# A graph network on one core: the own-row products made in the first node stage, and the second node stage run with its mixing two groups behind

### What is the reference?

```python
h = relu(layernorm(x))
m = concat(h[dst], h[src], edge_attr @ W_ee + b_ee) @ W_pre + b_pre
deg = max(cnt, 1); mean, mx, mn = segment mean, max, min of m by dst (0 without an edge)
std = sqrt(relu(segment_mean(m * m) - mean * mean) + EPS)
agg = concat(mean, mx, mn, std); s_log = log(deg + 1)
scaled = concat(agg, agg * (s_log / avg_log), agg * (avg_log / s_log))
x = x + (concat(h, scaled) @ W_post + b_post) @ W_lin + b_lin
h = relu(layernorm(x))          # and on into the second layer
```

### What does the change do?

The stage n0 multiplies each turned tile once by 384 columns instead of 128: the products for the edge's source, for the node as destination, and for the node's own part of the output. One ScalarE copy takes all three out of PSUM, GpSimd adds two biases, and the two own products go to a table that takes the place of h. The product banks in PSUM are no longer doubled. The counters of the one-hot rows become 16-bit. The stage n1 loads the two products; its turn of h, its own product and its own part of the projection are gone. The aggregates are turned for a group before the projection of the group behind it, mixing runs two groups behind instead of one and in halves, and normalising three behind.

```diff
-        h0_tab = dram("h0_tab", (NPAD, D))
+        own_tab = dram("own_tab", (GROUPS, P, 2 * ROWS))
...
-        w_a, w_b = R.sb("w_a", [P, D]), R.sb("w_b", [P, D])
+        w_in = R.sb("w_in", [P, 3, D])
...
-            iota_p = S.sb("iota_p", [P, P])
-            iota_q = S.sb("iota_q", [P, TILES])
+            iota_p = S.sb("iota_p", [P, P], U16)
+            iota_q = S.sb("iota_q", [P, TILES], U16)
...
-            ps = [S.ps(f"ps{i}", [P, 512]) for i in range(6)]
+            banks = S.ps("banks", [P, 6 * 512])
+            ps = [banks[:, i * 512:(i + 1) * 512] for i in range(6)]
...
+                parts = N0.sb("parts", [P, 2, 3, TPG, D])
...
+                count, prods = ps[0], banks[:, 2 * 512:6 * 512].rearrange("p (k w) -> p k w", w=512)
+                pt = [ps[1], N0.ps("pt1", [P, 512])]
...
+                        def store_own(g, u, r):
+                            ready(sp, biased, g)
+                            sp.dma_start(own_rows_of(g), parts[:, u, 1:3].rearrange("p q k d -> p (q k d)"))\
+                                .then_inc(own_out[u], 16)
+
+                        pipeline(sp, (0, load), (4, store_own))
...
+                        def add_biases(g, u, r):
+                            ready(pool, b_there, g)
+                            pool.tensor_tensor(parts[:, u, 1], parts[:, u, 1], row_bc(c_pre[:, :]), ALU.add)
+                            pool.tensor_tensor(parts[:, u, 2], parts[:, u, 2], row_bc(c_post[:, :]), ALU.add)\
+                                .then_inc(biased, 1)
+
+                        pipeline(pool, add_biases)
...
-                            drained(act, h_out, u, r)
...
+                            drained(act, own_out, u, r)
+                            act.copy(parts[:, u].rearrange("p q k d -> p k q d"),
+                                     prods[:, :, 0:3 * D].rearrange("p k (q d) -> p k q d", d=D)).then_inc(b_there, 1)
...
-                        pipeline(act, (1, relu), (1, store_h), (3, take_b), (3, store_b), (0, root))
...
+                        pipeline(act, (1, relu), (3, take_b), (3, store_b), (0, root))
...
-                            freed(pe, b_there, g)
+                            passed(pe, b_there, g)
                             for k in range(TPG):
-                                ins = pe.matmul(pb[u][:, k * D:(k + 1) * D], ht[:, u, k * P:(k + 1) * P], w_b[:, :],
-                                                start=True, stop=True)
...
+                                ins = pe.matmul(prods[:, k, 0:3 * D], ht[:, u, k * P:(k + 1) * P],
+                                                w_in[:, :, :].rearrange("p q n -> p (q n)"), start=True, stop=True)
...
-            aggt = S.sb("aggt", [P, 4, ROWS])
+            aggt = S.sb("aggt", [P, 2, 4, ROWS])
...
-            pt, pa = S.ps("pt", [P, ROWS]), S.ps("pa", [P, ROWS])
-            pq = [S.ps(f"pq{i}", [P, ROWS]) for i in range(2)]
+            pq = [S.ps(f"pq{i}", [P, ROWS]) for i in range(4)]
             py = [S.ps(f"py{k}", [P, 3 * D]) for k in range(TPG)]
...
-                    def add_bias(g, u, r):
+                    def add_own(g, u, r):
                         landed(pool, x_in, u, r)
                         pool.sem_inc(sent, 1)
-                        freed(pool, mix1, g)
+                        landed(pool, own_in, u, r)
                         pool.sem_inc(sent, 1)
-                        pool.tensor_tensor(xc[:, u], x[:, u], row_bc(c_post[:, :]), ALU.add).then_inc(xc_there, 1)
-
-                    unrolled(gather, add_bias)
+                        freed(pool, mix1, g, 2)
+                        pool.sem_inc(sent, 1)
+                        pool.tensor_tensor(xc[:, u], x[:, u], own[:, u, 1], ALU.add).then_inc(xc_there, 1)
+
+                    unrolled(gather, add_own)
...
-                        freed(sp, turned, g)
-                        sp.dma_start(h0[:, u, :, :], rows_of(h0_tab, g)).then_inc(h_in[u], 16)
+                        freed(sp, a_masked, g)
+                        sp.dma_start(own[:, u].rearrange("p q k d -> p (q k d)"), own_rows_of(g)).then_inc(own_in[u], 16)
...
-                    def turn_h0(g, u, r):
-                        landed(pe, h_in, u, r)
-                        passed(pe, h0t_there, g)
-                        turn(pe, pt, h0[:, u], turned)
-
-                    def times_a(g, u, r):
-                        ready(pe, h0t_there, g)
-                        passed(pe, a_biased, g)
-                        for k in range(TPG):
-                            ins = pe.matmul(pa[:, k * D:(k + 1) * D], h0t[:, u, k * P:(k + 1) * P], w_a[:, :],
-                                            start=True, stop=True)
-                        ins.then_inc(a_prod, 1)
-
                     def turn_agg(g, u, r):
                         for q in range(4):
                             if q == 0:
                                 ready(pe, shifted, g)
                             if q == 3:
                                 ready(pe, std_there, g)
-
-                            if q < 2:
-                                if not (isinstance(g, int) and g == 0):
-                                    pe.wait_ge(q_taken, g * 4 - 1 + q)
-                            else:
-                                pe.wait_ge(q_taken, g * 4 + q - 1)
-                            turn(pe, pq[q % 2], agg[:, u, :, q * D:(q + 1) * D], q_turned)
+                            if not (isinstance(g, int) and g == 0):
+                                pe.wait_ge(q_taken, g * 4 - 3 + q)
+                            turn(pe, pq[q], agg[:, u, :, q * D:(q + 1) * D], q_turned)
 
                     def project(g, u, r):
                         ready(pe, q_taken, g, 4)
                         for k in range(TPG):
-                            if k == 0:
-                                passed(pe, x1_there, g)
+                            if k % 2 == 0 and not (isinstance(g, int) and g == 0):
+                                pe.wait_ge(x1_there, g * 2 - 1 + k // 2)
                             for q in range(4):
-                                pe.matmul(py[k][:, :], aggt[:, q, k * P:(k + 1) * P],
-                                          w_agg[:, q, :, :].rearrange("p j n -> p (j n)"), start=(q == 0), stop=False,
-                                          skip_group_check=True)
-                            ins = pe.matmul(py[k][:, 0:D], h0t[:, u, k * P:(k + 1) * P], w_self[:, :],
-                                            start=False, stop=True, skip_group_check=True)
-                        ins.then_inc(prod, 1)
-
-                    def front(g, u, r):
-                        turn_h0(g, u, r)
-                        times_a(g, u, r)
-
-                    pipeline(pe, (1, turn_agg), (0, front), (1, project))
+                                ins = pe.matmul(py[k][:, :], aggt[:, u, q, k * P:(k + 1) * P],
+                                                w_agg[:, q, :, :].rearrange("p j n -> p (j n)"), start=(q == 0),
+                                                stop=(q == 3))
+                            if k % 2 == 1:
+                                ins.then_inc(prod, 1)
+
+                    pipeline(pe, (0, turn_agg), (1, project))
...
-                        ready(v, a_prod, g)
+                        landed(v, own_in, u, r)
                         passed(v, shifted, g)
-                        v.tensor_tensor(am[:, :, :], pa[:, :].rearrange("p (k d) -> p k d", k=TPG), row_bc(c_pre[:, :]),
-                                        ALU.add).then_inc(a_biased, 1)
+                        v.tensor_tensor(am[:, :, :], own[:, u, 0], scalars(g, S_HAS), ALU.mult).then_inc(a_masked, 1)
                         landed(v, got, u, r, 16 * TPG)
                         v.tensor_tensor(mean[:, :, :], A[:, :, 0:D], scalars(g, S_INV), ALU.mult).then_inc(means, 1)
+                        passed(v, var_there, g)
...
-                        ready(v, a_biased, g)
-                        v.tensor_tensor(am[:, :, :], am[:, :, :], scalars(g, S_HAS), ALU.mult).then_inc(a_masked, 1)
...
+                        for half in range(2):
+                            ks = (2 * half, 2 * half + 1)
+                            v.wait_ge(prod, g * 2 + (half + 1))
+                            for k in ks:
+                                ins = v.scalar_tensor_tensor(out=x1[:, u, k, :], in0=py[k][:, D:2 * D],
+                                                             scalar=scalar_of(g, S_LOG, k), in1=xc[:, u, k, :],
+                                                             op0=ALU.mult, op1=ALU.add)
+                            ins.then_inc(mix1, 1)
+                            v.wait_ge(mix1, g * 2 + (half + 1))
+                            for k in ks:
+                                ins = v.scalar_tensor_tensor(out=x1[:, u, k, :], in0=py[k][:, 2 * D:3 * D],
+                                                             scalar=scalar_of(g, S_ALOG, k), in1=x1[:, u, k, :],
```

(88 more changed lines are left out.)

### What did one profiled run look like?

How to read it: one execution, slowest core, us unless ns; L and a number is a source line. 1 busy time by engine, 2 the same in 40 slices (tenths; PEclk the granted TensorE clock), 3 DMA queues, 4 the chain that set the end, 5 groups by cost and what they waited for, 6 DMA issues and landing times. The chain is left out here.

```text
span 7184.5 us, 112197 instructions
## 1 busy us (share of the span) xinstructions
PE 5143.1 (72%) x26059; PEld 3871.1 (54%) x26060; DVE 4640.0 (65%) x13261; ACT 2856.3 (40%) x6284; POOL 3874.2 (54%) x3845
## 2 busy tenths in 40 slices
PE   4653888899999998888577677776566367466466
PEld 2442666566666666555455544444465356355455
DVE  5985777566666666333699788886289236146269
ACT  2552656333333333444466555554122123122122
POOL 0003666333333332777566577775774577676776
PEclk8886888899999999899798888888577568578578
DMA  4554666443443433344455566666488369379379
GB/s 162 172 166 72 204 202 203 157 136 129 135 134 129 138 131 109 117 120 124 122 175 174 174 205 200 204 204 187 120 235 228 99 190 288 112 205 285 105 208 262
DMA packets 1206410, 1206.94 MB, mean 168 GB/s; under 512 B 227820, under 2 KB 910596, under 8 KB 1205985
## 3 DMA queue, kind: packets, MB, share of 16 engines
q1 hardware_dynamic: 846624, 493.13, 24.5%
q0 software_dynamic: 144512, 337.01, 17.7%
q10 hardware_dynamic: 215040, 374.17, 13.9%
HBM read 647.14 MB, written 559.12 MB: 168 GB/s over the span
## 5 line engine op out<-in xcount | busy, mean ns | idle before, releaser
L1912 PE MATMUL p_acc<-p_ring,p_hot 128*128 x6272 | 1285.5, 376 | 866.9 <-ACT p_hot L1898 783.5
L1912 PEld LDWEIGHTS p_acc<-p_ring,p_hot 128*128 128x128 f32 x6272 | 1153.0, 263 | 1000.1 <-issue 988.6
L1882 POOL DMA_INDIRECT p_ring<-z_tab,r_src_i x1176 | 1123.8, 956 | 516.4 <-issue 336.4
L1898 ACT CAST p_hot<-m_s 128x512 f32<-128x512 uint8 x784 | 481.5, 618 | 1677.2 <-POOLq L1888 1466.7
L1213 PE MATMUL n_py<-r_w_agg,n_aggt 128*128 128x384 f32 x3136 | 1077.7, 487 | 1.1 <-DVE n_x L1268 1.1
L1213 PEld LDWEIGHTS n_py<-r_w_agg,n_aggt 128*128 128x128 f32 x3136 | 567.4, 191 | 312.7 <-ACT n_aggt L1298 1.3
L1157 POOL TENSOR_TENSOR n_xc<-n_x,r_c_post 128x512 f32<-128x512 f32 x98 | 125.1, 1277 | 896.7 <-DVE n_x L1256 896.6
L425 ACT ACTIVATE n_h<-n_x,n_ln_shift,n_ln_scale 128x128 f32<-128x128 f32 x1176 | 484.1, 482 | 220.5 <-DVE n_ln_shift L418 220.5
L447 POOL DMA_INDIRECT e_rows<-b_tab,r_src_i x392 | 424.5, 1083 | 244.0 <-issue 137.7
L1359 POOL DMA_INDIRECT dn_tab<-m_dlog,r_first_i x392 | 421.6, 1076 | 177.3 <-issue 114.2
L447 POOL DMA_INDIRECT e_rows<-m_tab,r_src_i x392 | 374.6, 956 | 249.9 <-ACT e_scaled L1584 124.7
(11 more groups left out here) (308 smaller groups left out, 11324.0 us busy)
## 6 DMA issues: line engine op xcount, KB each, us to landing
e_tab<-e_res ACTq DMA_DIRECT2D x98, 1024.0 KB
e_tab<-e_res ACTq DMA_DIRECT2D x98, 776.0 KB
z_tab<-p_z SPq DMA_DIRECT2D x294, 256.0 KB
h_tab<-n_h ACTq DMA_DIRECT2D x196, 256.0 KB, 3.6
n_h<-h_tab SPq DMA_DIRECT2D x196, 256.0 KB
y_tab<-p_total SPq DMA_DIRECT2D x196, 256.0 KB
p_y<-y_tab SPq DMA_DIRECT2D x196, 256.0 KB
n_x<-in_x SPq DMA_DIRECT2D x194, 256.0 KB
```

Of the source, the lines that this page charges most:

```text
L1882: pool.indirect_dma_start(out=self.ring[:, slot * D:(slot + 1) * D], out_offset=None, in_=self.table[:, :], in_offset=bass.IndirectOffsetO ...
L1898: act.copy(self.hot[:, t % TPG, :], s8[:, t, :]).then_inc(self.hot_there, 1)
L1912: ins = pe.matmul(self.acc[:, bass.ds(node * D, D)], self.hot[:, t % TPG, k * P:(k + 1) * P], self.ring[:, bass.ds(at[s] * D, D)], start=F ...
```

### How long did it take before?

| stretch of the span, us | PE busy | DVE busy | ACT busy | POOL busy | granted clock | DMA share | GB/s |
|---|---|---|---|---|---|---|---|
| 82 to 532 (n0) | 278.81 | 413.67 | 247.23 | 0 | 0.87 | 0.52 | 169 |
| 900 to 1320 (most of e0) | 348.84 | 294.24 | 240.57 | 263.08 | 0.80 | 0.63 | 204 |
| 1320 to 2872 (n1) | 1451.82 | 996.76 | 576.41 | 511.75 | 1.00 | 0.40 | 130 |

### What happened to the run time?

Slower: a run takes 2.7% more time than it did.

The changed kernel takes 7372.92 us, the median of four runs (7353.85 to 7384.87), 1.0273 times the kernel before (95% interval 1.0254 to 1.0292). It is slower, where 7120 us and faster were forecast. One of the four runs of the kernel before taken beside it, at 7397.73 us, was a slow one, and the ratio leaves it out.

What follows compares the result with a forecast made beforehand. The prediction took a VectorE-GpSimd loop through the gather, about 15.1 us a group, to bound n1 instead of TensorE: 7165 - 65 (n1) + 20 (n0) = 7120 us, range 7000 to 7215.

Steps and rivals of the forecast that it cites:

- a loop of GpSimd's add, the next gather, its landing, and VectorE's aggregates and mixing: In n1, this loop between VectorE and GpSimd closes: 13.3 us plus landing, 14.5 to 15.8 us a group, about 15.1.
- The landing of the gather: In n1, gathers with 2 KB rows land an estimated 1.2 to 2.5 us after their issue ends.
- The low end of the range: For n1's gather landing: about 1.2 us after issue ended, read from a gather with rows of 512 bytes.
- a gain of 65 us: In n1, about 15.1 us a group instead of 15.8 saves 65 us over 98 groups.
- That TensorE's clock would take part of the gain: In n1, TensorE idles about 2 us a group, and a fallen clock can take part of that.
- The first node stage, forecast 20 us longer: In n0, one set of product banks chains matmuls to a wider copy: 4.4 to near 5 us against 4.6; 20 us added.
- The work of TensorE without the turn and the own products: In n1, about 12.3 us a group instead of 15.8; some 340 us back were TensorE still the limit.
- The prediction's strongest way to a slower kernel: In n1, gathers landing after 3.5 us and a fallen clock: 16.8 us a group, kernel about 7270 us; slower given 0.20.

### Why was the prediction wrong?

**The main cause.** In the second node stage the change moved VectorE's mixing from one group behind the aggregates to two, and left GpSimd's order of steps as it was: gather, then an add that waits for mixing, then the next gather. The add of a group waits for the mixing of the group two before it. Before, that mixing was done one round earlier; now it comes after the aggregates of the same round. With that, each gather is issued only when VectorE is nearly ready to use it, and its whole issue and landing stand in a loop of 17.8 us a group, against 15.8 us a group of TensorE before. With the add alone moved behind the next group's gather the kernel took 6828.85 us, and 12.1 us a group. So the lost lead costs 544 us, and all other parts of the change together gain some 345 us: 6828.85 us is 0.9519 times the kernel before.

**That a loop of GpSimd's add, the next gather, its landing, and VectorE's aggregates and mixing would bind the second node stage, rather than TensorE: right.** The forecast was 13.3 us a group plus the landing. Measured without the landing: 6.7 us to the end of the gather's issue, 4.2 us of aggregates and 2.4 us of mixing, 13.3 us.

**The landing of the gather, forecast at 1.2 to 2.5 us after its last issue: wrong, and the step that failed.** It was 4.5 us, in the mean of the groups too (4.53). That made a group 17.7 us long, where 15.1 were forecast and 15.8 measured before: 184 us more over 98 groups. At its start and end the stage took some 18 us less, so its loss was 166.5 us, where a gain of 65 us had been forecast.

The low end of the range was a misread row. It had been taken from a gather of 512-byte rows in the edge stage, as the time from the end of an issue at 1015.58 to a product of TensorE at 1016.80. But that issue was the first of the next group. A group's first product needs all four transfers of its own group, and the buffers hold two groups, so GpSimd starts a group's gather when TensorE is through with the group two before it. GpSimd's rows in the trace of before show this at the first of each four:

```profile
1007.71 0.94 POOL L447 DMA_INDIRECT e_rows<-b_tab,r_src_i  x1 [3.36 <-PE e_pt L1030]
1010.90 0.94 POOL L447 DMA_INDIRECT e_rows<-b_tab,r_src_i  x1 [2.25 <-issue]
1012.14 0.94 POOL L447 DMA_INDIRECT e_rows<-b_tab,r_src_i  x1 [0.30 <-issue]
1013.39 0.94 POOL L447 DMA_INDIRECT e_rows<-b_tab,r_src_i  x1 [0.30 <-issue]
...
1021.25 0.94 POOL L447 DMA_INDIRECT e_rows<-b_tab,r_src_i  x1 [1.19 <-PE e_pt L1030]
```

The group that TensorE waited for at 1016.80 was issued from 1007.71 to 1014.33, and the four issues from 1014.64 on belong to the one behind it. So the landing of 512-byte rows was 2.5 us there, not 1.2 us. That is already the high end of the range, which had been a guess upward from 1.2 us for rows of 2 KB. With rows cut from 2 KB to 512 bytes in the second node stage itself, the landing was 2.7 us on average and the kernel took 7188.82 us. So going from 512 bytes to 2 KB a row is worth 1.9 us of a group here. The loads beside the gather matter little: cut from 768 KB a group to 16 KB, with the rows at 2 KB, they left a landing of 4.2 us and a kernel of 7345.03 us.

The kernel before already showed the right size, for the same transfer, though nothing waited for it. Its last gather of a group was issued at 2021.56 and its issue ended at 2022.70. The transfer engines were busy for 3.3 to 4 us more (stretch in us; busy time and count of the engines; clock, DMA share, GB/s), and the gathers' own queue still moved packets from 2026.0 to 2026.5:

```profile
2022.70:2026.70 4.00, 4.00 (x16) 2.41 (x15) 3.40 (x6) 0.57 (x1) 0.00 (x0) 1.00 0.74 239
2026.70:2028.00 1.30, 1.30 (x7) 0.90 (x6) 0.00 (x0) 0.78 (x2) 0.00 (x0) 1.00 0.02 8
```

The Trainium skill (DMA: Bandwidth & Descriptors, on the anatomy of one DMA) gives for one transfer issued by GpSimd about 2.0 us plus its bytes at 436 GB/s. For the last transfer of a group by itself that is an estimate of 2.6 us with rows of 2 KB, and of 2.2 us with rows of 512 bytes. The traces show 4.5 and 2.7 us from the end of its issue, so the short rows come near it, and the long ones, with three more transfers of 256 KB issued in the 5 us before, do not. Here the measurement decides.

**That TensorE's clock would take part of the gain: it fell, but cost next to nothing.** Over the stage the granted clock was 0.89 instead of 1.00. In one group of the changed kernel TensorE idled 3.8 us for the aggregates, and then ran at 0.50, its lower level of 1.2 GHz. The projection that followed was still done at 2021.90, 3 us before the mixing that needs it (2024.86):

```profile
2007.00:2012.50 5.50, 5.50 (x20) 4.50 (x19) 4.64 (x21) 3.52 (x7) 2.38 (x3) 0.50 0.07 13
2021.90:2024.40 2.50, 0.00 (x1) 0.00 (x0) 2.50 (x6) 0.00 (x0) 0.00 (x0) 1.00 0.00 0
```

In the second stretch TensorE does nothing again. Over the whole stage VectorE waited for the projection 10.9 us in 4 times, 466.5 us in 98 times before. The fallen clock is a result of the wait, not the cause of the time: with the add behind the gather it was back at 0.99 with the same work on TensorE.

**The first node stage, forecast 20 us longer: right in number, by luck.** What stands ahead of the second node stage is 18.6 us longer. The chain was rightly named: one set of product banks ties 2.8 us of matmuls to a copy of 1.42 us (2.6 and 1.4 us had been estimated), and TensorE waits 69 us for the copy. But the forecast lay between 4.4 us a group at full clock, which against its 4.6 us of before would be a gain of 20 us, and 5 us at a low clock. Measured, from the first copy of the products to the last, a group took 4.66 us, against 4.50 us before, and at a clock of 0.99. So the chain was 0.26 us longer than forecast, the low clock did not come, and the two errors made up for each other.

**The work of TensorE without the turn and the own products, forecast at 12.3 us a group: right.** It shows once the loop is open, at 12.1 us, and the second node stage then takes 365.7 us less than before (1203.6 us), where some 340 us were named for this case. The 2.6 us for each eight matmuls in that sum is not the 2.75 us of the row it was read from, which would give 12.9 us.

**The prediction's strongest way to a slower kernel** was named as a landing of 3.5 us with a fallen clock, 16.8 us a group and about 7270 us. Its own terms give 7283 us: 98 us in the second node stage and 20 in the first. It was this way that the time ended, by the landing alone, which was longer still. It had been given too little chance: the 65 us of gain hung on a landing that was under 2.5 us, and no row of this transfer stood behind that.

**What stays open.** With rows of 512 bytes the landing is still 2.7 us, and nothing was taken away to see what it is made of; the stores beside the gather were in every run. The message stage ran 21.7 us shorter after, with unchanged code. Its copies ran from first to last in 534.9 us before, in 513.1 us after, and in 514.0 to 519.9 us in the three more kernels that have the change; of the kernel before there is one profile only. GpSimd's scatter there took 1020 ns a transfer instead of 1076; why, was not tried. The ratio of the runs stands for some 196 us, and the two profiled executions differ by 167.6 us: the profiled one was the fastest of its four after, 19 us under their median, and before it was itself longer (7186.24 us) than the three timed runs.

### What carries over to other kernels?

A number of groups by which one engine's step is set back changes the lead of every step that waits for it, and in an engine that works in order it changes also the lead of what stands behind the waiting step. Before moving a step, list for each transfer what it is issued behind and who uses it next: here one number in the order of GpSimd's steps was worth 544 us. When a hidden transfer comes onto the path, take its landing from where that same transfer runs in the trace, by when the transfer engines fall idle after its last issue, and not from a smaller one elsewhere. Where a landing is read from a wait, first find by the buffers which issues the waiting instruction needs: the nearest issue ahead of it in time may be the next group's.

### What was not expected of the hardware?

Taking away 768 KB of loads a group that went out at the same time as the gather brought only 28 us, 0.3 us a group, although the transfer engines were nearly full while both ran:

```profile
2013.00:2014.00 1.00, 1.00 (x5) 0.57 (x3) 0.82 (x3) 0.65 (x2) 0.69 (x2) 1.00 1.10 373
...
2016.00:2017.00 1.00, 1.00 (x5) 0.60 (x4) 0.00 (x0) 0.00 (x0) 0.15 (x1) 1.00 1.08 365
...
2020.00:2021.00 1.00, 1.00 (x4) 0.57 (x3) 0.36 (x1) 0.00 (x0) 0.00 (x0) 1.00 0.02 8
```

These are stretches of 1 us in one group of the changed kernel's second node stage: a DMA share of 1.08 to 1.10 at 365 to 373 GB/s, and idle once the gather has landed. A full share did not mean that the loads were what the gather waited for; three quarters of its own bytes taken away brought 184 us.
